# Causal zeroing on GpSimd after the exponential, in place of mask matmuls before it, in a transformer block with a gated cross-attention

**Profiler page.** The page is one execution under the profiler, slowest core; times in us unless marked ns, Lnnn a source line. Parts: engine busy times, 40 slices in busy tenths (PEclk is TensorE's granted clock), DMA queues, the critical chain, the costliest instruction groups (busy, mean ns, idle before and its releaser), DMA issues.

```text
span 2470.1 us, 36994 instructions
## 1 busy us (share of the span) xinstructions
PE 2228.2 (90%) x14784; PEld 1323.9 (54%) x14784; DVE 1403.5 (57%) x2828; ACT 988.0 (40%) x1649; POOL 350.7 (14%) x479
## 2 busy tenths in 40 slices
PE   5789999999999999999999999999999999999876
PEld 2345546464554646556464554646455464655553
DVE  4456656465565755656475665746556574655443
ACT  1425253443524435253443525344352534435231
POOL 1010021202002120110202002120200212020111
PEclk7779999999999999999999999999999999999888
DMA  5323021030201203030120202102020120300000
GB/s 150 113 57 86 10 71 44 26 80 26 89 10 45 69 21 86 10 95 19 37 69 29 86 10 71 43 28 79 24 91 10 57 57 21 86 12 10 9 9 9
DMA packets 82475, 120.72 MB, mean 49 GB/s; under 512 B 15360, under 2 KB 38080, under 8 KB 82304
## 3 DMA queue, kind: packets, MB, share of 16 engines
q1 hardware_dynamic: 80000, 109.96, 15.7%
q0 software_dynamic: 2304, 8.39, 1.0%
HBM read 75.32 MB, written 41.94 MB: 47 GB/s over the span
## 4 chain that ended last, share of the span: by engine, by line
PE 69%; DVE 17%; ACT 7%; issue 2%; SPq 2%; POOL 1%; DVEq 1%; DMA 0%; ACTq 0%; POOLq 0%
PE bank L1300 10%; PE bank L1063 7%; PE bank L1233 5%; PE acc L1181 5%; PE bank L1220 5%; PE wide L1118 4%; DVE negm L888 3%; DVE stats L840 3%; PE wide L1192 3%; PE bank L1248 3%; PE bank L1052 3%; PE wide L1164 3%; PE bank L1238 3%; PE bank L1249 2%; PE bank L1252 2%
## 5 line engine op out<-in xcount | busy, mean ns | idle before, releaser
L729 ACT ACTIVATE probs<-wide 128x1024 f32<-128x1024 f32 (+3 forms) x512 | 331.6, 702 | 258.2 <-PE wide L1169 256.7
L888 DVE TENSOR_REDUCE negm<-wide 128x2 f32<-128x768 f32 (+3 forms) x352 | 388.3, 1122 | 45.0 <-PE wide L1126 41.4
L611 POOL TENSOR_TENSOR rstd<-ve,neg_half 128x4 f32<-128x4 f32 x96 | 101.0, 1052 | 1996.3 <-DVE ve L845 1996.3
L1164 PE MATMUL wide<-q_st,k_st 50*128 50x512 f32 (+3 forms) x1024 | 205.7, 416 | 31.2 <-DVE wff_lo L993 12.0
L1181 PE MATMUL acc<-probs,v_sa 128*32 128x512 f32 (+3 forms) x2048 | 199.7, 464 | 16.1 <-DVE weighed_sb L919 16.1
L1118 PE MATMUL wide<-k_st,q_st 48*128 48x128 f32 (+3 forms) x1024 | 186.1, 416 | 20.5 <-DMA k_st<-d_k 9.4
L1052 PE MATMUL bank<-ident,xh 128*128 128x128 f32 x640 | 123.2, 302 | 75.8 <-DVE xh L856 62.5
L1164 PEld LDWEIGHTS wide<-q_st,k_st 50*128 50x128 f32 x1024 | 108.2, 187 | 116.6 <-ACT probs L729 49.5
L1118 PEld LDWEIGHTS wide<-k_st,q_st 48*128 48x128 f32 x1024 | 91.4, 201 | 133.0 <-issue 102.3
L1248 PE MATMUL bank<-wff_hi,gT_hi 128*128 128x256 f32 x512 | 149.0, 291 | 0.0
L1052 PEld LDWEIGHTS bank<-ident,xh 128*128 128x128 f32 x640 | 76.8, 146 | 129.8 <-issue 61.8
(11 more groups left out here) (164 smaller groups left out, 4163.0 us busy)
## 6 DMA issues: line engine op xcount, KB each, us to landing
q_st<-d_q SPq DMA_DIRECT2D x192, 128.0 KB, 3.3
k_st<-d_k SPq DMA_DIRECT2D x192, 128.0 KB, 3.4
d_q<-parts SPq DMA_DIRECT2D x64, 256.0 KB, 2.0
d_k<-parts SPq DMA_DIRECT2D x64, 256.0 KB, 2.0
xh<-in_x_dram SPq DMA_DIRECT2D x16, 512.0 KB, 4.2
xs<-in_x_dram SPq DMA_DIRECT2D x16, 512.0 KB, 3.9
out_dram<-gates POOLq DMA_DIRECT2D x16, 512.0 KB, 3.5
probs<-in_L_xattn_Wff_dram SPq DMA_DIRECT2D x2, 1024.0 KB, 10.6
```

The source lines that it names most:

```text
L729: act.activation(probs[:, st % 2, 2 * pr:2 * pr + 2, kb * P:T], ps[:, :, 0:T - kb * P], ACT.Exp, scale=ATT_SCALE).then_inc(S["exp_done"], 1)
L888: dve.tensor_reduce(negm[:, qb, h:h + 2 * per].rearrange("p (m e) -> p e m", e=2), ps[:, :, 0:per * w].rearrange("p a (h w) -> p a h w", w ...
L1164: pe.matmul(ps[:, i, 0:T - kb * P], k_st[64 * i:64 * i + SA_KM, m, kb * P:kb * P + P], q_st[64 * i:64 * i + SA_KM, m, kb * P:T], start=Tru ...
```

**Old kernel.**

| | before |
|---|---|
| median of 3 runs | 2472.14 us (2468.76 to 2473.7) |
| profiled execution | 2471.84 us, span 2470.1 us |
| TensorE busy | 2228.2 us, 90% |
| VectorE busy | 1403.5 us, 57% |
| ScalarE busy | 988.0 us, 40% |
| GpSimd busy | 350.7 us, 14% |
| chain that ended last, by engine | TensorE 69%, VectorE 17%, ScalarE 7% |

**Reference program.**

```python
# first layer
qkv = x @ Wqkv
attn = jnp.einsum('bhtd,bhsd->bhts', q, k) * scale
attn = jnp.where(causal, -jnp.inf, attn)
attn = jax.nn.softmax(attn, axis=-1)
out = jnp.einsum('bhts,bhsd->bhtd', attn, v)
x = x + _self_attn(layer_norm(x, g1, b1), Wqkv, Wproj_sa, bproj_sa)
x = x + _cross_attn(layer_norm(x, g2, b2), cond, Wq_ca, Wkv_ca, Wproj_ca, bproj_ca)
h = layer_norm(x, g3, b3)
x = x + (gelu(h @ Wff1 + bff1) @ Wff2 + bff2)
# second layer
tok = input_tokens @ W_proj + b_proj
attn = softmax(jnp.einsum('bnd,bsd->bns', prev_states, tok) / sqrt(D))
routed = attn @ tok
u, r = sigmoid(concat @ W_u + b_u), sigmoid(concat @ W_r + b_r)
cand = jnp.tanh(concatenate([r * ps_n, in_n]) @ W_n + b_n)
return _ln((1.0 - u) * prev_states + u * cand)
```

**Patch.** The four mask matmuls after each pair of score matmuls go. After the exponential, GpSimd zeroes the masked part of the diagonal block of four heads with one `affine_select`, and the weighing waits for that. The weighing of a step comes two steps behind its scores. `ORDER` is rearranged, the second filling turn gets a list of its own, the context transposes move to the end of stage A, the splitting of the feed-forward weights is spread over two filling turns and their load moved to the start, and GpSimd no longer waits for the output store (ScalarE does, before it reuses the buffer).

```diff
             for st in range(lo, hi):
-                steps += [("A", "st", st)] if st < NS else []
-                steps += [("A", "pv", st - 1)] if st else []
-                if st and st % NT == 0:
+                if st >= 2:
+                    steps += [("A", "pv", st - 2)]
+                if st >= 2 and st % NT == 1:
                     steps += [("A", "norm", st // NT - 1)]
+                steps += [("A", "st", st), ("A", "hide", st)] if st < NS else []
...
-            steps_of("Bproj.0 Bproj.1 Bln2_stat") + attend(0, 1) + steps_of("Fnew Ffin_stat") + attend(1, 2)
-            + steps_of("Bln2_norm BctxT") + attend(2, 4) + steps_of("Ffin_norm")
-            + steps_of("Bln2T Pload_p Bk2 Bq2 Bv2 Aload_ctx") + attend(4, 5) + steps_of("Bmax2.0")
...
+            attend(0, 1) + steps_of("Aload_ctx Bproj.0 Bproj.1 Bln2_stat") + steps_of("Fnew") + attend(1, 2) + steps_of("Ffin_stat") + attend(2, 3)
+            + steps_of("Bln2_norm Bk2") + attend(3, 4) + steps_of("Ffin_norm")
+            + steps_of("Bln2T Pload_p Bq2 Bv2") + attend(4, 5) + steps_of("Bmax2.0 Bmax2.1")
...
+        ORDERS = {"fill1": (
+            steps_of("Pload_p Aload_ctx Aload_x") + attend(0, 3) + steps_of("Pln1_stat") + attend(3, 4)
+            + steps_of("Pln1_norm") + attend(4, 6) + steps_of("Pln1T Pq") + attend(6, 7) + steps_of("Pk") + attend(7, 8)
+            + steps_of("Pstack0") + attend(8, 18) + steps_of("Pstack1 Aprepare.1 Pv.0 Pv.1") + maxes(0, NMAX)
+            + steps_of("Psplit Pnegm Abias_a Aready ActxT"))}
...
-                pool.wait_ge(S["y_stored"], n("y_stored", b, 16))
-                pool.tensor_tensor(mark[:, :], neg_half[:, 0:1], neg_half[:, 0:1], ALU.mult).then_inc(S["y_left"], 1)
...
+            def hide(b, st):
...
+                kb = st % NT
+                pool.wait_ge(S["exp_done"], n("exp_done", b, 2 * st + 2))
+                block = probs[:, st % 2, :, kb * P:kb * P + P]
+                pool.affine_select(out=block, in_=block, compare_op=ALU.is_ge, fill=0.0, base=0,
+                                   pattern=[[0, HG], [1, P]], channel_multiplier=-1).then_inc(S["hidden"], 1)
...
-            def prepare(b, _):
...
-                if now.phase != "fill0":
+            def prepare(b, w):
...
+                if now.phase != ("fill0", "fill1")[w]:
                     return
-                dve.wait_ge(w_in, N_LOAD)
...
+                dve.wait_ge(ff_in, 32)
...
                     for i in range(2):
-                        pe.matmul(ps[:, i, 0:T - kb * P], k_st[64 * i:64 * i + SA_KM, m, kb * P:kb * P + P],
-                                  q_st[64 * i:64 * i + SA_KM, m, kb * P:T], start=True, stop=False)
-                    for s in range(2):
-                        for i in range(2):
-                            rows, cols_s = slice(64 * i, 64 * i + 64), slice(64 * s, 64 * s + 64)
-                            last = pe.matmul(ps[:, i, cols_s], mask_bf[rows, s, :], halves_bf[rows, s, cols_s],
-                                             start=False, stop=(s == 1))
+                        last = pe.matmul(ps[:, i, 0:T - kb * P], k_st[64 * i:64 * i + SA_KM, m, kb * P:kb * P + P],
+                                         q_st[64 * i:64 * i + SA_KM, m, kb * P:T], start=True, stop=True)
...
-                pe.wait_ge(S["exp_done"], n("exp_done", b, 2 * st + 2))
+                pe.wait_ge(S["hidden"], n("hidden", b, st + 1))
```

More of the change, by code:

```diff
@@ L93, in build @@
         neg_half = sb("neg_half", [P, NT])
-        mark = sb("mark", [P, 1])
         table_mark = sb("table_mark", [P, 1])
@@ L130, in build @@
         gT_hi, probs = sb_over("gT_hi", [P, NFF, T], f32r, "probs", [P, 2, HG, T], f32)
-        ff_f32 = probs[:, :, :, :].rearrange("p w f t -> p w (f t)")
         turned, packed = weighed_sb[:, 0], weighed_sb[:, 1]
@@ L155, in build @@
         h3_hi, h3_lo = h3_parts[:, 0], h3_parts[:, 1]
+        ff_f32 = gates[:, :, :, :].rearrange("p (w k) f t -> p w (k f t)", w=2)
         xT, t_r, t_u, cand = (gates[:, k, :, :] for k in range(4))
@@ L205, in build @@
         ORDER = (
-            steps_of("Bproj.0 Bproj.1 Bln2_stat") + attend(0, 1) + steps_of("Fnew Ffin_stat") + attend(1, 2)
-            + steps_of("Bln2_norm BctxT") + attend(2, 4) + steps_of("Ffin_norm")
-            + steps_of("Bln2T Pload_p Bk2 Bq2 Bv2 Aload_ctx") + attend(4, 5) + steps_of("Bmax2.0")
[L209 to L214, removed]
+            attend(0, 1) + steps_of("Aload_ctx Bproj.0 Bproj.1 Bln2_stat") + steps_of("Fnew") + attend(1, 2) + steps_of("Ffin_stat") + attend(2, 3)
+            + steps_of("Bln2_norm Bk2") + attend(3, 4) + steps_of("Ffin_norm")
+            + steps_of("Bln2T Pload_p Bq2 Bv2") + attend(4, 5) + steps_of("Bmax2.0 Bmax2.1")
+            + attend(5, 6) + steps_of("Bmax2.2 Bmax2.3 Bsplit2") + attend(6, 7) + steps_of("BtokT Pln1_stat")
+            + attend(7, 8) + steps_of("Bnegm2") + attend(8, 9) + steps_of("Pln1_norm Bst2.0 Bst2.1")
+            + attend(9, 10) + steps_of("Pln1T Bpv2.0 Bnorm2.0") + attend(10, 11) + steps_of("Pq Bpv2.1 Bnorm2.1") + attend(11, 12) + steps_of("Bst2.2 Bst2.3") + attend(12, 13)
+            + steps_of("Bpv2.2 Bnorm2.2 Bpv2.3 Bnorm2.3")
+            + attend(13, 14) + steps_of("Pk Pprepare.0 Pstack0") + attend(14, 15) + steps_of("Bproj2.0 Bproj2.1") + attend(15, 16) + steps_of("Bln3_stat Aprepare.1") + attend(16, 17) + steps_of("Bln3_norm Pstack1 Pload_rest Btable_gelu")
+            + attend(17, 18) + steps_of("Pv.0 Bln3T Pv.1 Bff1.0"))
         at = 0
         for f in range(1, NFF):
-            hi = at + 1
+            hi = at + 2 * (f % 2) - (f == 7)
             ORDER += steps_of(f"Bff1.{f}") + maxes(at, hi)
@@ L230, in build @@
             at = hi
-        ORDER += steps_of("Bn.0 Bn.1 Abias_a Pprepare")
+        ORDER += steps_of("Bn.0 Bn.1 Abias_a Aready ActxT")
+        ORDERS = {"fill1": (
[3 more added lines that the diff above has]
+            + steps_of("Psplit Pnegm Abias_a Aready ActxT"))}
         AHEAD = {"P": 3, "A": 2, "B": 1, "F": 0}
@@ L237, in build @@
                   "drain0": (B - 3, "FBA"), "drain1": (B - 2, "FB"), "drain2": (B - 1, "F")}
-        PHASES = {name: (j, [x for x in ORDER if x[0] in stages]) for name, (j, stages) in PHASES.items()}
+        PHASES = {name: (j, [x for x in ORDERS.get(name, ORDER) if x[0] in stages])
+                  for name, (j, stages) in PHASES.items()}
         BEFORE = {"fill0": [], "fill1": ["fill0"], "fill2": ["fill1"], "loop": ["fill2", "loop"],
@@ L268, in build @@
             ("max_stacked", 64),
-            ("exp_done", len(ST_UNITS)), ("pv_used", NG * NT),
+            ("exp_done", len(ST_UNITS)), ("hidden", NS), ("pv_used", NG * NT),
             ("pv_turned", NG), ("sum_inv", NG), ("pv_divided", NG), ("att_done", NG // 2), ("x1_done", 2),
@@ L283, in build @@
         sem("y_stored", 16)
-        sem("y_left", 1)
         BANK_OF = {
@@ L292, in build @@
             "negm": [(("negmT", 0), ("nmT_done", 1))],
-            "ctxT": [(("ctxT", 0), ("ctxT_done", 1))],
             "k2": [(("k2", 0), ("k2_done", 1))],
@@ L325, in build @@
         ACC_OF = {("pv", NT * g): [(("pv", g), ("pv_turned", g + 1))] for g in range(NG)}
+        ACC_OF["ctxT", 0] = [(("ctxT", 0), ("ctxT_done", 1))]
         ACC_OF["ra", 0] = [(("r", 0), ("tr_done", 1))]
@@ L425, in build @@
         w_in = es.enter_context(nc.semaphore("w_in"))
+        ff_in = es.enter_context(nc.semaphore("ff_in"))
         prepared = es.enter_context(nc.semaphore("prepared"))
@@ L433, in build @@
         N_FIRST = 16 * (len(COLS) + 2)
-        N_LOAD = 16 * (6 + 6 + 2 * NC + 2 * 2 * HG)
+        N_LOAD = 16 * (6 + 4 + 2 * NC + 2 * 2 * HG)
         block = es.enter_context(nc.Block())
@@ L455, in _ @@
             assert loads[first_in] == N_FIRST
+            for k, w in enumerate((l0_wff1, l0_wff2)):
+                sp.dma_start(ff_f32[:, k].rearrange("p (f n) -> p f n", n=w.shape[1]),
+                             w.rearrange("(f p) n -> p f n", p=P)).then_inc(ff_in, 16)
             def load_rest(b, _):
@@ L463, in load_rest @@
                     load(row[:, :], v.rearrange("(a n) -> a n", a=1).broadcast_to((P, D)))
-                for k, w in enumerate((l0_wff1, l0_wff2)):
-                    load(ff_f32[:, k].rearrange("p (f n) -> p f n", n=w.shape[1]),
-                         w.rearrange("(f p) n -> p f n", p=P))
                 for dst, w in ((wq_ca, l0_wq_ca), (w_u, l1_w_u), (w_r, l1_w_r), (w_n, l1_w_n)):
@@ L617, in step @@
                 def step(b, _):
+                    if now.phase == "fill1":
+                        pool.wait_ge(w_in, N_LOAD)
                     pool.wait_ge(S[ready], n(ready, b, count))
@@ L635, in finish @@
                 pool.dma_start(out_v[b[0] + b[1]], y_sb[:, :, :]).then_inc(S["y_stored"], 16)
-                pool.wait_ge(S["y_stored"], n("y_stored", b, 16))
-                pool.tensor_tensor(mark[:, :], neg_half[:, 0:1], neg_half[:, 0:1], ALU.mult).then_inc(S["y_left"], 1)
```

(32 more changed lines are left out.)

**Predicted.** TensorE was taken as the bound, busy about 135.7 of 145 us. 16 x (8.1 - 2.5), about 90 us, plus 24 us in the fill gave 2472 - 114 = 2358 us, range 2315 to 2410 us.

**Effect.** Change in run time: -0.47%.

The kernel after takes 2460.34 us (median of 20 runs, 2452.83 to 2466.61), the kernel before in the same session 2472.87 us (20 runs). The ratio is 0.9953, with a 95% interval of 0.9939 to 0.9967. That is 12.5 us less where 114 us less was forecast. The profiled execution took 2464.87 us with a span of 2463.2 us.

The account below looks back on a forecast made before the run.

Parts of the forecast that it names:

- the price of the mask matmuls: On TensorE: 2048 mask matmuls with 129.9 us of busy time go, 8.1 us for each of 16 sequences.
- 8.1 us saved, one for one: In each turn, 8.1 us of mask busy time leaves TensorE and shortens the turn almost equally, if new waits stay hidden.
- New waiting: On TensorE in each turn: exponential and zeroing not wholly hidden, GpSimd taking steps in order; 2.5 us allowed, an estimate.
- One for one: In the loop: TensorE idles only some 9.4 us per turn, so work taken off it shortens the turn almost equally.
- The fill: In the new filling turns: 12.0 us wait for split feed-forward weights mostly goes, weights load earlier; 24 us gained in all.
- The drain: Behind the loop: no term of its own; the sum took 8.1 - 2.5 us for all 16 sequences.
- GpSimd's load: On GpSimd: 16 zeroings of at most 1.2 us add at most 19 us to 21.5 us per turn; no bound.
- The way to the other side: Zeroings stuck behind GpSimd's in-order waits stall TensorE, say 10 us a turn, near 2490 us; chance of slower 0.08.

**Why the prediction was wrong.**

It forecast 2358 us (2315 to 2410) and 2460.34 us were measured, 0.9953 of before. The direction was right; the size was not.

The main cause is the price of the mask matmuls, the largest term of its sum. The prediction took their busy time, 129.9 us or 8.1 us per sequence, as what TensorE would save almost one for one. With the masks alone left out of the kernel before, it got 15.6 us faster (ratio 0.9930, 0.9912 to 0.9948); with them put back into the kernel after, it got 33 us slower. Both steps of "8.1 us saved, one for one" failed. The masks were worth less work than they showed: a turn of the loop fell from 146.43 to 144.92 us, and its work at the full clock (the turn less TensorE's waits and less half of its time at 1.2 GHz) by 3.29 us, not 8.1, since about half of their recorded time lay over that of the score matmuls: a step took 0.67 us with them and 0.43 without, while they showed 0.47 us of busy time. Over 16 sequences that is 53 us in place of 130. And of those 3.29 us, 1.78 us came back as waits and lower clock.

By stretches of the two profiled executions, the thirteen turns of the loop were to give 13 x 5.6 = 73 us and gave 23; the rest of the 114 us, 41 us, was to come from fill and drain, the turns ahead of the loop and behind it, which got 16 us longer. About half of what is missing thus lies there. All that the change does besides leaving the masks out came to nothing measurable in sum: it ended at 0.9953 of before (0.9939 to 0.9967), and leaving out the masks alone gave 0.9930, where the prediction had 16 us of net cost for the rest.

- **New waiting, 2.5 us per turn allowed.** The size was met by luck: waits rose by 1.16 us, and the lower clock took 0.62 us more, but hardly for the reason given. GpSimd is waited for 0.77 us per turn, and without the zeroing the turn was the same (144.91 against 144.92 us). The larger waits stood elsewhere in the new list, for the cross-attention's maxima (2.3 us), the final norm (1.9 us, behind which the queries ran 5.17 instead of 3.70 us) and the exponential (1.35 us), while others of the old list went.
- **One for one.** What is taken off TensorE comes back largely as waits and lower clock. In the best order found, masks in place of the zeroing gave the same time (2383.5 and 2385.9 us) with 3.5 us more of TensorE work per turn; with neither of the two it was 2362.4 us, and the turn only 1.0 us shorter than with the masks. The waits that grew there are for VectorE; that its chain sets the turn is read from them, and no run shortened that chain to show it.
- **The fill, 24 us forecast as gained.** Up to VectorE's first `tok`, which marks the first turn, it took 276.5 us against 269.6. The 12.0 us wait for the split feed-forward weights did go, but 9.8 us of waits for the row maxima came, and the attention steps of that fill ran longer, at a mean clock of 0.79 with the zeroing and 0.84 without. Without the zeroing that mark came at 260.6 us, though the median fell by only 7.5 us.
- **The drain, not priced.** The first turn without stage P (a sequence's first norm, queries, keys and row maxima) took 133.8 instead of 124.6 us. Neither the zeroing nor the missing masks explain it: it took 133.9 us without the zeroing, 133.5 with the masks put back, and 124.9 in the kernel before without masks. The order of the list bears on it, since six placements changed gave 122.8 us; but with the old order and the zeroing it was 135.4 us, so which part of the change lengthened it stays open.
- **GpSimd's load.** Right: 647 ns per zeroing, under the bound of 1.2 us, and 31 to 32 us of work in 145 us.
- **The way to the other side,** zeroings stuck behind GpSimd's queue, to near 2490 us, did not happen here, but it is real: with the old order and the zeroing, TensorE waited 7.3 us per turn for GpSimd and the kernel took 2564.7 us.

What the change gains is thus what is left of the 3.3 us per turn: 1.5 us in the loop, 23 us over thirteen turns, less 6.9 in the fill and 9.2 in the drain (6.8 us in the profiled executions, 12.5 us between the medians). The order was worth more than the masks: six placements changed in the list brought the kernel after from 2460.34 to 2385.86 us.

That the lower clock follows the waits is read from stretches of the trace; which wait brings it down in which turn was not separated further.

**What to carry to other kernels.**

Price a small matmul by the distance between the starts of its neighbours with and without it, not by its busy time: here 0.24 us for 0.47 us shown. Before counting on work taken off the fullest engine, add up its waits and its time at the lower clock, and ask which other engine's chain sets the next wait. Where a step is moved to an engine with a queue of its own, the order of the list decides: with the same zeroing the kernel was 90 us slower than before in one order, and in another the zeroing left the loop's turn unchanged.

**What the runs showed of the hardware that was not expected.**

A change that removes a wait can lose half of the gain to the clock. Spreading the cross-attention's maxima took 2.5 us of waits from a turn but added 2.5 us at 1.2 GHz; moving one attention step left the waits as they were but took 4.3 us at 1.2 GHz away. Both gained 1.5 us per turn. Equal turn times near 143.4 us in three kernels with 7.9 to 10.6 us of waits looked like a fixed step of the turn's length; half a set of masks added to one of them gave 144.93 us and showed that it is none.

Eight mask matmuls of 64x64 in bf16 lengthened a step by 0.23 us where their recorded time was 0.47 us, the same in two orders of the list (medians 0.667 against 0.433 us in the old one, 0.665 against 0.432 in the new).
